# A spectral convolution of eight images: small products two images behind, tables and mix weights later in the load queue, and images 5 to 7 raw in one mix

**Trace summary.** How to read it: one execution, slowest core, us unless ns; L and a number is a source line. 1 busy time by engine, 2 the same in 40 slices (tenths; PEclk the granted TensorE clock), 3 DMA queues, 4 the chain that set the end, 5 groups by cost and what they waited for, 6 DMA issues and landing times.

```text
span 147.9 us, 5730 instructions
## 1 busy us (share of the span) xinstructions
PE 122.4 (83%) x2574; PEld 71.2 (48%) x2574; DVE 58.4 (39%) x119; ACT 35.8 (24%) x85; POOL 38.9 (26%) x21
## 2 busy tenths in 40 slices
PE   6757587999998899999789399999995999978300
PEld 5513233545453545455558297666563565543100
DVE  1033843464645465464327720343341443342200
ACT  3000410111110111111305612534332444233100
POOL 8999000405555190919350000000000000000000
PEclk9999999999999999999999999999999999999965
DMA  4999999999999999200000000079999999999996
GB/s 109 350 361 276 370 353 348 349 394 350 391 354 359 354 353 343 91 4 0 4 0 7 0 4 4 4 246 333 339 345 339 337 342 343 340 342 336 347 343 235
DMA packets 34438, 37.35 MB, mean 252 GB/s; under 512 B 800, under 2 KB 33824, under 8 KB 34416
## 3 DMA queue, kind: packets, MB, share of 16 engines
q1 hardware_dynamic: 34272, 36.94, 75.7%
q10 hardware_dynamic: 144, 0.07, 0.4%
HBM read 20.22 MB, written 16.78 MB: 250 GB/s over the span
## 4 chain that ended last, share of the span: by engine, by line
PE 54%; DMA 21%; SPq 10%; ACT 4%; issue 3%; DVE 2%; DVEq 0%
PE ps L556 16%; DMA x_ring<-x 16%; PE ps L373 10%; DMA out<-rows 5%; PE ps L535 4%; PE ps L515 4%; PE ps L390 4%; PE ps L361 3%; PE ps L495 3%; SPq L334 3%; ACT mixin L610 3%; SPq L315 3%; PE ps L426 2%; SPq L322 2%; PE ps L445 2%
## 5 line engine op out<-in xcount | busy, mean ns | idle before, releaser
L373 PE MATMUL ps<-x_ring,k_wide 64*64 64x512 f32 x256 | 31.2, 602 | 6.9 <-DMA x_ring<-x 6.9
L713 DVE STREAM_TRANSPOSE y_sb<-ps 128x1024 f32<-128x1024 f32 x16 | 20.0, 1250 | 31.5 <-PE ps L373 31.5
L556 PE MATMUL ps<-cols,k_wide 128*64 128x330 f32 (+1 forms) x192 | 30.4, 464 | 0.7 <-ACT rows L585 0.7
L585 DVE COPY rows<-ps 128x330 f32<-128x330 f32 (+1 forms) x24 | 12.6, 525 | 19.6 <-PE ps L556 17.0
L556 PEld LDWEIGHTS ps<-cols,k_wide 128*64 128x64 f32 x192 | 13.2, 136 | 13.5 <-issue 4.7
L373 PEld LDWEIGHTS ps<-x_ring,k_wide 64*64 64x64 f32 x256 | 8.3, 132 | 20.9 <-issue 12.3
L857 POOL TENSOR_TENSOR spread<-parts,k_wide 128x960 f32<-128x960 f32 (+2 forms) x6 | 10.1, 1688 | 23.6 <-ACT parts L637 23.6
L585 ACT COPY rows<-ps 128x330 f32<-128x330 f32 (+1 forms) x24 | 11.0, 463 | 18.7 <-PE ps L556 13.0
L361 PE MATMUL ps<-idle 128*128 128x256 f32 x46 | 13.5, 442 | 1.2 <-DVE idle L704 1.2
L390 PE MATMUL ps<-y_sb,k_wide 64*64 64x96 f32 x512 | 14.2, 248 | 0.0
L859 POOL TENSOR_TENSOR acc<-acc,spread 128x960 f32<-128x960 f32 (+2 forms) x6 | 12.6, 2093 | 0.5
(11 more groups left out here) (59 smaller groups left out, 93.4 us busy)
## 6 DMA issues: line engine op xcount, KB each, us to landing
x_ring<-x SPq DMA_DIRECT2D x16, 1024.0 KB, 12.0
out<-rows SPq DMA_DIRECT2D x16, 640.0 KB, 6.0
out<-rows SPq DMA_DIRECT2D x8, 768.0 KB, 7.5
w_sb<-mix_w SPq DMA_DIRECT2D x2, 960.0 KB, 12.3
k_wide<-wide SPq DMA_DIRECT2D x1, 528.0 KB, 11.8
k_tab<-narrow SPq DMA_DIRECT2D x1, 361.2 KB, 10.0
k_wide<-wide SPq DMA_DIRECT2D x1, 354.0 KB, 12.1
k_wide<-wide SPq DMA_DIRECT2D x1, 128.0 KB, 5.7
```

The lines of the kernel that those rows point to most:

```text
L373: last = nc.tensor.matmul(ps[64 * t:64 * t + 64, 2 * g + e, :], k_wide[rows_in, O_LT + 64 * r:O_LT + 64 * r + 64], x_ring[rows_in, u, 8 * ...
L556: last = nc.tensor.matmul(ps[64 * g:64 * g + 64, B_F[k % 3], 0:nt * NW], const(O_LH + s * H + r * H // 2, (1, H // 2)), cols[:, u, 6 * g:6 ...
L585: return copy(view(rows[:, u, s, r, 0:1], (3 * 2 * H, nt), (H - HALF, 2), (1, HALF)), view(ps[:, B_F[k % 3], 0:1], (NW, nt), (HALF, 2), (1 ...
L713: nc.vector.transpose(view(y_sb[:, g, 0, 0, 0:1], (1, 1024)), view(ps[:, 2 * g, 0:1], (1, 1024))).then_inc(y_out, 1)
```

**Old kernel.**

| what | value |
| --- | --- |
| time, median of 3 runs | 151.29 us (150.51 to 154.11) |
| the profiled execution's own time | 149.94 us |
| its span in the profile | 147.9 us |
| PE (TensorE matmul) busy | 122.4 us, 83% of the span |
| DVE (VectorE) / ACT (ScalarE) / POOL (GpSimd) busy | 58.4 / 35.8 / 38.9 us |
| read from HBM / written | 20.22 MB / 16.78 MB |
| last matmul of `stage1` starts | 67.6 us |
| the mix (240 matmuls) | 84.03 to 88.73 us |
| first store is issued | 95.72 us |
| mean granted TensorE clock | 0.978 of full speed |

**Reference program.**

```python
# first layer: a 3x3 filter per image, made from the image's own mean
lf   = tanh(batch_norm(x.mean(axis=(2, 3)) @ conv_w.T))
low  = (reflected_3x3_patches(x) * lf).sum(taps)
x    = (low * (inside_all + 1) - inside_all * x.mean(axis=(2, 3))) * lamb_l + x * (lamb_h + 1)
# second layer: 20 x 20 Hartley modes, mixed over channels
x_ht = fft(x).real - fft(flip(x)).imag
out_ht[:, :, :20, :20] = compl_mul2d(x_ht[:, :, :20, :20], w1)
y    = hartley(out_ht) / (H * W)
for ax in range(4):            # ax 0 runs over the images
    y = blur_axis(y, ax, gauss(sigma=1, radius=4))
return y * (abs(fftfreq(W)) <= 0.25)
```

**Patch.**

- The load queue: the small part of `narrow` and `conv_wt` come ahead of image 1, the coefficient table behind the first half of image 2, the sums' tables behind its second half, the mix weights and the last tables behind image 7.
- The small products of an image (`logits` to `mode_sums`) run one image later in the loop than before, with `spec` in a ring of three; behind the loop stands a new order of `edge_sums`, `coefficients`, `mode_sums` and `logits`, with fewer `keep_busy` fillers.
- Only images 0 to 4 go through the blur's sums before the mix. The parts of images 5, 6 and 7 are placed raw as three more columns (11 in place of 8), the mix handles 88 columns instead of 64 in four banks instead of three, and VectorE adds the mixed raw images with the blur's weights to the mixed images (`add_shares`, 18 additions) before and during the drain.
- VectorE's loop over the output images is unrolled.

```diff
+    EARLY = 5
+    NCOL = N + N - EARLY
+    PER_BANK = 512 // (2 * J * NCOL)
+    weight = blur_matrix(N)
+    shared_at = np.cumsum(np.count_nonzero(weight[:, EARLY:], axis=1)).tolist()
...
-        spec = sb("spec", [128, 2, SLOTS, 32])
+        spec = sb("spec", [128, 3, SLOTS, 32])
...
-        parts = sb("parts", [128, 2, 2, HALFP])
+        parts = sb("parts", [128, 2, 3, HALFP])
...
-        mixin = sb("mixin", [128, HALFP, J, 3, N])
-        mixed = sb("mixed", [Q * C, N, S * J, BPAD])
+        mixin = sb("mixin", [128, HALFP, J, 3, NCOL])
+        mixed = sb("mixed", [Q * C, NCOL, S * J, BPAD])
...
-        B_TURN, B_MIX = 1, 5
+        B_TURN, B_MIX = 1, (0, 5, 6, 7)
...
             load(0, 0)
             sp.dma_start(k_wide[:, O_RU:O_BT], wide[:, O_RU:O_BT]).then_inc(turn_in, 16)
             load(0, 1)
+            sp.dma_start(k_tab[:, P_OWN:], narrow[:, P_OWN:]).then_inc(filter_in, 16)
+            sp.dma_start(conv_sb[:, :], conv_wt).then_inc(filter_in, 16)
             load(1, 0)
-            sp.dma_start(k_tab[:, :], narrow).then_inc(filter_in, 16)
-            sp.dma_start(conv_sb[:, :], conv_wt).then_inc(filter_in, 16)
             load(1, 1)
+            load(2, 0)
+            sp.dma_start(k_tab[:, P_TAB:P_OWN], narrow[:, P_TAB:P_OWN]).then_inc(table_in, 16)
+            load(2, 1)
             sp.dma_start(k_wide[:, O_BT:O_TW], wide[:, O_BT:O_TW]).then_inc(sums_in, 16)
-            load(2, 0)
-            load(2, 1)
             part = S * Q * MODES // 2
             for n in range(3, N):
                 for g in range(2):
                     load(n, g)
-                if n < 5:
-                    cut = slice((n - 3) * part, (n - 2) * part)
-                    sp.dma_start(w_sb[:, cut, :], mix_w[:, cut, :]).then_inc(weights_in[n - 3], 16)
-                if n == 5:
-                    sp.dma_start(k_wide[:, O_TW:], wide[:, O_TW:]).then_inc(rest_in, 16)
+            for i in range(2):
+                cut = slice(i * part, (i + 1) * part)
+                sp.dma_start(w_sb[:, cut, :], mix_w[:, cut, :]).then_inc(weights_in[i], 16)
+            sp.dma_start(k_wide[:, O_TW:], wide[:, O_TW:]).then_inc(rest_in, 16)
...
-                    pe.wait_ge(parts_done, n)
+                    pe.wait_ge(parts_done, n if n < N - 2 else (n - 1))
...
+                if n == 0:
+                    pe.wait_ge(table_in, 16)
...
+                if n >= N - 3:
+                    pe.wait_ge(lf_done, min(n + 2, N))
+                if n > 0:
+                    pe.wait_ge(parts_done, n)
...
             pe.wait_ge(tables_in, 16)
             for n in range(N):
                 stage1(n, 0)
+                if n > 2:
+                    edge_sums(n - 3)
+                if n > 0:
+                    stage2(n - 1, 1)
+                if n > 2:
+                    mode_sums(n - 3)
+                stage1(n, 1)
                 if n > 1:
-                    edge_sums(n - 2)
-                if n > 0:
-                    stage2(n - 1, 1)
+                    logits(n - 2)
+                stage2(n, 0)
                 if n > 1:
-                    mode_sums(n - 2)
-                stage1(n, 1)
-                if n > 0:
-                    logits(n - 1)
-                stage2(n, 0)
-                if n > 0:
-                    coefficients(n - 1)
+                    coefficients(n - 2)
+            logits(N - 2)
             stage2(N - 1, 1)
+            edge_sums(N - 3)
+            coefficients(N - 2)
+            mode_sums(N - 3)
+            logits(N - 1)
             edge_sums(N - 2)
+            coefficients(N - 1)
             mode_sums(N - 2)
-            logits(N - 1)
-            keep_busy(2)
-            coefficients(N - 1)
-            keep_busy(3)
             edge_sums(N - 1)
             mode_sums(N - 1)
             pe.wait_ge(rest_in, 16)
-            keep_busy(8)
+            keep_busy(2)
             for half in weights_in:
                 pe.wait_ge(half, 16)
             pe.wait_ge(mixin_dve, 1)
             pe.wait_ge(mixin_act, 1)
+            pe.wait_ge(placed, N - EARLY)
+            pe.wait_ge(placed_dve, 1)
+            pe.wait_ge(placed_act, 1)
             for b in range(MODES):
+                at = (b % PER_BANK) * 2 * J * NCOL
                 for q in range(Q):
-                    at = (b % 8) * 2 * J * N
                     for s in range(S):
                         last = nc.tensor.matmul(
-                            view(ps[q * C:(q + 1) * C, B_MIX + b // 8, at:at + 1], (1, 2 * J * N)),
+                            view(ps[q * C:(q + 1) * C, B_MIX[b // PER_BANK], at:at + 1], (1, 2 * J * NCOL)),
                             w_sb[:, (s * Q + q) * MODES + b, :],
                             mixin[:, q * MODES + b, :, 1 - s:3 - s, :], start=(s == 0), stop=(s == 1))
-                if b % 8 == 7 or b == MODES - 1:
+                if b % PER_BANK == PER_BANK - 1 or b == MODES - 1:
                     last.then_inc(mix_done, 1)
...
+                if shared_at[n] > 0:
+                    pe.wait_ge(share_step, shared_at[n])
...
-            keep_busy(2)
             pe.wait_ge(gaps_zero, 1)
-            pe.wait_ge(mixed_dve, 1)
-            pe.wait_ge(mixed_act, 1)
+            pe.wait_ge(mixed_dve, 2)
+            pe.wait_ge(mixed_act, 2)
...
+
+        def place_sums(j):
 
             part = slice(C * j, C * j + C)
-            return copy(view(mixin[part, 0, j, 0, 0:1], (N, 2), (J * 3 * N, Q * MODES), (1, N)),
-                        view(acc[part, 0, 0:1], (Q * MODES, 2), (1, Q * MODES), (PLANE, N)))
+            return nc.vector.tensor_copy(
+                view(mixin[part, 0, j, 0, 0:1], (NCOL, 2), (J * 3 * NCOL, Q * MODES), (1, N)),
+                view(acc[part, 0, 0:1], (Q * MODES, 2), (1, Q * MODES), (PLANE, N)))
 
         def place_minus_odd(j):
+
             part = slice(C * j, C * j + C)
-            return nc.scalar.mul(view(mixin[part, 0, j, 2, 0:1], (J * 3 * N, Q * MODES), (1, N)),
+            return nc.scalar.mul(view(mixin[part, 0, j, 2, 0:1], (J * 3 * NCOL, Q * MODES), (1, N)),
                                  view(acc[part, 0, 0:1], (1, Q * MODES), (PLANE, N)), -1.0)
+
+        def place_raw(copy, n, j):
+
+            part, at = slice(C * j, C * j + C), N + n - EARLY
+            return copy(view(mixin[part, 0, j, 0, at:at + 1], (NCOL, 3), (J * 3 * NCOL, HALFP)),
+                        parts[part, n % 2, :, :])
...
-                nc.scalar.copy(view(parts[:, n % 2, 0, 0:1], (1, PLANE)),
-                               ps[:, B_SMALL, AT_SUM:AT_SUM + PLANE]).then_inc(parts_done, 1)
+                if 1 < n:
+                    act.wait_ge(acc_done, min(n - 1, EARLY))
+                if n - 2 >= EARLY:
+                    act.wait_ge(placed, n - 1 - EARLY)
+                done = nc.scalar.copy(view(parts[:, n % 2, 0, 0:1], (1, PLANE)),
+                                      ps[:, B_SMALL, AT_SUM:AT_SUM + PLANE])
+                if n >= EARLY:
+                    done = nc.scalar.mul(parts[:, n % 2, 2, :], ps[:, B_SMALL, AT_SUM:AT_SUM + HALFP], -1.0)
+                done.then_inc(parts_done, 1)
...
-            for n in range(N):
+            for n in range(N - 3):
                 if n > 0:
                     keep_basis(n - 1)
                     keep_parts(n - 1)
                 filters(n)
+            keep_basis(N - 4)
+            keep_parts(N - 4)
+            filters(N - 3)
+            filters(N - 2)
+            keep_basis(N - 3)
+            act.wait_ge(acc_done, EARLY)
+            act.wait_ge(zeroed, 2)
+            place_minus_odd(0)
+            keep_parts(N - 3)
+            filters(N - 1)
+            keep_basis(N - 2)
+            place_minus_odd(1)
+            keep_parts(N - 2)
             keep_basis(N - 1)
+            place_minus_odd(2)
             keep_parts(N - 1)
-
-            act.wait_ge(last_share, 1)
-            act.wait_ge(zeroed, 2)
-            for j in range(J):
-                last = place_minus_odd(j)
-            last.then_inc(mixin_act, 1)
-
-            act.wait_ge(mix_done, 1)
-            unmix(nc.scalar.copy, 0)
-            act.wait_ge(mix_done, 3)
-            unmix(nc.scalar.copy, 2).then_inc(mixed_act, 1)
+            place_minus_odd(3).then_inc(mixin_act, 1)
+            act.wait_ge(parts_done, N)
+            place_raw(nc.scalar.copy, N - 1, 0)
+            place_raw(nc.scalar.copy, N - 1, 1).then_inc(placed_act, 1)
+            for i in range(2):
+                act.wait_ge(mix_done, 2 * i + 1)
+                unmix(nc.scalar.copy, 2 * i).then_inc(mixed_act, 1)
...
+                if n > 1:
+                    products(n - 2)
             turn_columns(N - 1)
+            products(N - 2)
+            dve.wait_ge(acc_done, EARLY)
+            dve.wait_ge(zeroed, 2)
+            place_sums(0)
             products(N - 1)
-
-            dve.wait_ge(acc_done, N - 1)
+            place_sums(1)
+            place_sums(2)
+            place_sums(3).then_inc(mixin_dve, 1)
+
```

(175 more changed lines are left out.)

**After the run.** Faster: a run takes 3.8% less time than it did.

The kernel after takes 145.19 us (median of 4 runs, 144.43 to 146.24) against 151.5 us before (4 runs), a ratio of 0.962 with a 95% interval of 0.956 to 0.968. The profiled execution, the longest of the four, took 146.24 us, its span is 144.4 us (147.9 before).

A forecast was written before the change was run, and what follows sets the result against it. The prediction took the stores at about 340 GB/s to set the end: mix 6 us earlier, 1.8 given back, first store 4.3 earlier, additions costing perhaps 0.5. It forecast 147.3 us, 143.8 to 150.5 in 8 of 10 cases.

The forecast's parts named there:

- The stores set the end at 340 GB/s, so the change is worth what it moves the first store, 4.3 us.: Drain: stores from slice 26 set the end; first store 4.3 us earlier is the gain, unless the drain slows.
- The queue starts image 2 at 21.1, image 3 near 29.0 and image 7 near 59, and ends the last transform at 67.6.: Load queue: tables moved behind image 2's first half start images sooner; last transform ends about 3 us earlier, not 70.6.
- From the last transform to the mix 10.5 us instead of 13.4.: Ahead of the mix: most placing runs beside the last small products; 10.5 us, so the mix starts 6 us earlier.
- The mix grows from 4.7 to 6.5 us with its columns.: Mix: 88 columns instead of 64 lengthen it from 4.7 to 6.5 us, giving back 1.8 us.
- The additions cost the drain 0.5 us.: Drain: 18 additions on VectorE, an estimated 0.25 us each, cost perhaps 0.5 us.
- the way to the other side: Before the mix: fewer fillers lower the clock, mix and first turn at half speed, additions delay stores; 154 us, slower 0.07.

**Why the prediction was right about the time and wrong about where it comes from.**

**The main cause of the measured outcome is the place of one tile.** The larger tiles of the change push `rows`, which the stores read, from 96 bytes past a multiple of 256 bytes in each partition to a multiple of 256, and the stores go from about 340 to about 380 GB/s. With `rows` alone moved back by 96 unused bytes the changed kernel took 149.55 us, ratio 0.992 to the kernel before, and with 128 bytes 149.19 us, 0.991, in place of 145.19 us and 0.962. So 4.3 to 4.6 of the 5.7 us (0.0285 and 0.0302 of 151 us) hang on the place of that tile, and all the rest of the change gives 1.1 to 1.4 us. This is no difference between chips: timed in the same session as the 149.55 us, the changed kernel with six fillers in place of two took 145.41. With nothing but `rows` moved onto a multiple of 256, the kernel before drained in 48.7 us instead of 52.2. What the place gives the kernel before in time is less certain: 3.6 to 3.9 us by two runs on one multiple, 0.5 to 2.0 by two runs on another.

This is the drain, from the first store to the end of the span, in all the profiled executions:

| kernel | start of `rows` past a multiple of 256 | first store, us | end, us | drain, us |
| --- | --- | --- | --- | --- |
| before | 96 | 95.72 | 147.9 | 52.2 |
| before, `rows` moved by 160 bytes | 0 | 96.31 | 145.0 | 48.7 |
| before, `rows` moved by 416 bytes | 0 | 98.64 | 148.9 | 50.3 |
| after | 0 | 95.12 | 144.4 | 49.3 |
| after, six fillers ahead of the mix | 0 | 93.53 | 142.8 | 49.3 |
| after, load queue of before | 0 | 97.86 | 147.3 | 49.4 |
| after, `rows` moved by 96 bytes | 96 | 93.68 | 146.4 | 52.7 |
| after, `rows` moved by 128 bytes | 128 | 94.57 | 146.9 | 52.3 |

Only the place sorts the drains; old and new instructions don't.

Point by point:

- *The stores set the end at 340 GB/s, so the change is worth what it moves the first store, 4.3 us.* This step failed. The first store came 0.6 us earlier in the profiled execution, and 2.0 and 2.2 us (93.68 and 93.53) in two variants whose clock stayed up in the mix. The drain, predicted 0.5 us longer, got 2.9 us shorter. I took the rate of the stores as given, although a change of tile sizes moves all tiles behind them.
- *The queue starts image 2 at 21.1, image 3 near 29.0 and image 7 near 59, and ends the last transform at 67.6.* This term was too large. Measured in the profiled execution: 21.86, 30.15, 60.96 and 69.50; in three other traces with the same queue and order, 20.24 to 20.67, 29.43 to 29.55, 60.40 to 60.45 and 68.94 to 68.98. So image 2 came as early as predicted or earlier in those, but the gain at the end of the last transform is 1.1 to 1.7 us and not 3. Image 3 now waits for its own data, and ahead of these the same bytes stand in both queues. Later TensorE lost 1.06 us in one gap, from 51.93 us on. (The coefficient table has 300 KB, not 298, which changes nothing.) With the old load queue put back alone, that transform ended at 71.70 us and the kernel took 148.21 us: in the new kernel the queue is worth 3 us. What it is worth in the kernel before was not measured, and how much of the 3 us the new order of the small products uses up is not shown, as with the old queue in the new kernel image 2's data came 1.4 us later than in the kernel before.
- *From the last transform to the mix 10.5 us instead of 13.4.* Measured 10.3. This was right: from ScalarE's copy of the last image's `parts` to the mix it took 2.5 us instead of 5.7. But ScalarE was not alone at its end: GpSimd's copies of the raw parts finished with it.
- *The mix grows from 4.7 to 6.5 us with its columns.* It took 8.10 us in the profiled execution, 3 us of it at half clock, and 6.84 us with six fillers in place of two, where the clock stayed up. The term was too small by 0.3 us, and the lower clock added 1.3 us. The fall of the clock was the way to the other side that the prediction named; it came for three microseconds and in some executions only (with two fillers, in three traces of four).
- *The additions cost the drain 0.5 us.* They took 0.32 us each instead of the estimated 0.25. At the same place of `rows` the changed kernel's drains are 52.3 and 52.7 us against 52.2, and 49.3 to 49.4 against 48.7 and 50.3: so the term was small, as predicted, and is not clear of the spread. In the drain VectorE still waits 14.9 us for TensorE ahead of its copies of rows, so the additions found room.
- *Time.* 147.3 us was predicted (its own terms, 4.3 less 0.5 from 151.29, give 147.5), 145.19 measured, inside the range of 143.8 to 150.5, and faster as forecast. By the causes that the prediction named it would have been near the 149.2 to 149.6 us of the variants with the stores at the old rate, within 2% of the kernel before; the difference came from one that it did not name. That the forecast came so near was luck.

**What to carry to other kernels.**

When a change resizes tiles, look where the tiles behind them land, above all one that a full-rate store reads: put it on a multiple of 256 bytes in the partition with a tile of unused bytes, and compare kernels only with that held fixed. A gain in a stage that the change doesn't touch (here the rate of the stores, 340 to 380 GB/s) is the sign to look for such a cause before crediting the change. And an earlier start of a stage counts only at the wait that ends last: in the profiled execution 4.2 us at the mix became 0.6 at the first store.

**What the runs showed of the hardware that was not expected.**

- Stores of 1 KB pieces from SBUF to HBM ran at about 380 GB/s from a tile on a multiple of 256 bytes, and at about 340 both 96 and 128 bytes past one. The image loads ran at about 350 in all these kernels, so here the stores can be the faster direction.
- TensorE is nearly the limit of the drain as well: in the kernel after, the chain of waits runs on TensorE from the first store to 135.70 us. That this comes of the faster stores is not shown, as with nothing but `rows` moved onto a multiple of 256 one store still stands in the chain of the kernel before, with 5.76 us.
- GpSimd's copies of 32x180 elements took 0.50 to 1.39 us each, VectorE's one copy of the same shape 0.47 us and ScalarE's 0.51 us.
